# Context products of batch 0 in fp32 and at the head of the queue, value bias on VectorE, biases split later

**Profile.** One profiled execution on the slowest core, in us unless ns is written; L12 is line 12 of the kernel. 1 busy time (PEld: TensorE's weight loads), 2 busy tenths in 40 slices (PEclk: granted clock), 3 DMA queues, 4 the chain that ended last, 5 costly groups with the idle time before them and its releaser, 6 DMA issues.

```text
span 135.8 us, 2669 instructions
## 1 busy us (share of the span) xinstructions
PE 126.4 (93%) x998; PEld 119.2 (88%) x998; DVE 80.2 (59%) x202; ACT 78.2 (58%) x165; POOL 71.3 (53%) x90
## 2 busy tenths in 40 slices
PE   6959999699999999799999999999999999999980
PEld 2438998699899999699999989999989999999980
DVE  0269489779957676955796876762726412423212
ACT  0467899487576559867663684457197630356300
POOL 4113799968999969664551344362145350054600
PEclk9999999999999999999999999999999999999997
DMA  3999985000000000000000110000200000200002
GB/s 57 328 254 389 390 250 190 0 0 2 2 5 0 0 5 2 0 0 0 5 0 0 39 39 5 0 2 5 77 0 2 0 0 5 77 0 5 0 0 77
DMA packets 4721, 7.52 MB, mean 55 GB/s; under 512 B 608, under 2 KB 2720, under 8 KB 4580
## 3 DMA queue, kind: packets, MB, share of 16 engines
q1 hardware_dynamic: 4190, 7.09, 15.8%
q10 hardware_dynamic: 518, 0.25, 0.9%
HBM read 6.29 MB, written 1.05 MB: 54 GB/s over the span
## 4 chain that ended last, share of the span: by engine, by line
PE 76%; DVE 8%; ACT 6%; DMA 4%; issue 3%; POOL 2%; POOLq 0%
PE bank L1104 31%; PE bank L1117 17%; PE bank L1008 7%; PE bank L981 4%; PE bank L1068 4%; DMA kvs<-in_bias 4%; PE bank L1090 3%; PE bank L1030 2%; PE bank L971 2%; PE bank L1040 1%; PE bank L1050 1%; PE bank L1076 1%; ACT xn L422 1%; PE bank L1012 1%; DVE sc_up L789 1%
## 5 line engine op out<-in xcount | busy, mean ns | idle before, releaser
L1104 PE MATMUL bank<-xh_home,wug 128*128 128x256 f32 x384 | 49.4, 284 | 0.0
L1104 PEld LDWEIGHTS bank<-xh_home,wug 128*128 128x128 f32 x384 | 47.3, 191 | 0.2
L305 POOL TENSOR_TENSOR hs<-front,hs 128x256 fp32r<-128x256 f32 x32 | 23.7, 747 | 32.8 <-ACT hs L526 32.8
L517 ACT ACTIVATE front<-bank,vecs 128x256 f32<-128x256 f32 x32 | 15.0, 472 | 19.1 <-PE bank L1104 19.1
L809 DVE SCALAR_TENSOR_TENSOR front<-bank,sc_up,front 128x256 f32<-128x256 f32 x32 | 15.2, 480 | 16.0 <-ACT front L517 16.0
L1117 PE MATMUL bank<-wdh,hs 128*128 128x256 f32 x192 | 23.8, 284 | 0.0
L1117 PEld LDWEIGHTS bank<-wdh,hs 128*128 128x128 f32 x192 | 23.4, 191 | 0.1
L526 ACT CAST hs<-front 128x256 fp32r<-128x256 f32 x32 | 12.8, 400 | 4.5 <-DVE front L809 4.4
L1008 PE MATMUL bank<-wqkv,xT 128*128 128x256 f32 x96 | 14.5, 289 | 0.0
L1008 PEld LDWEIGHTS bank<-wqkv,xT 128*128 128x128 f32 x96 | 12.7, 189 | 0.9 <-ACT xT L429 0.5
L646 DVE BATCH_NORM_STATS2 st<-x_res 128x6 f32<-128x256 f32 x24 | 9.0, 415 | 5.3 <-DMA x_res<-in_x 5.1
(11 more groups left out here) (103 smaller groups left out, 204.9 us busy)
## 6 DMA issues: line engine op xcount, KB each, us to landing
wd_a<-in_w_d SPq DMA_DIRECT2D x1, 1024.0 KB, 9.6
front<-in_w_ug SPq DMA_DIRECT2D x2, 512.0 KB, 10.8
back<-in_w_ug SPq DMA_DIRECT2D x2, 512.0 KB, 5.3
out<-x_res SPq DMA_DIRECT2D x8, 128.0 KB, 1.9
wd_b<-in_w_qkv SPq DMA_DIRECT2D x3, 256.0 KB, 5.1
x_res<-in_x SPq DMA_DIRECT2D x1, 512.0 KB, 8.1
back<-in_ctx_t SPq DMA_DIRECT2D x1, 260.0 KB
x_res<-in_x SPq DMA_DIRECT2D x1, 256.0 KB, 6.7
```

What stands on the lines that cost most here:

```text
L305: g.tensor_tensor(hs[:, 1, n % JB, :], sg[:, n % RING, :], hs[:, 0, n % JB, :].bitcast(F32), ALU.subtract)\
L517: a.activation(sg[:, n % RING, :], B("GU", n)[:, 0:SEQ], ACT.Silu, scale=vecs[:, V_WSUG + JB + j:V_WSUG + JB + j + 1]).then_inc(s["sg"], 1)
L1104: ins = mm(dst[:, n * SEQ:(n + 1) * SEQ], wug[:, wa, k, at_col + j * P:at_col + (j + 1) * P], xh[b][:, xb, k, :], start=(i == 0), stop=(i ...
```

**Timings so far.**

| | before |
|---|---|
| time, median of 3 runs | 137.56 us (137.55 to 137.78) |
| profiled execution | 137.59 us, span 135.8 us |
| TensorE busy | 126.4 us, 93% of the span |
| VectorE, ScalarE, GpSimd busy | 80.2, 78.2, 71.3 us |
| mean granted TensorE clock | 0.993 |
| TensorE idle, 0 to 8.40 us | 1.3 us ahead of the first product on zeros, 1.4 us ahead of the first transpose |
| TensorE idle, 23.5 to 24.9 us | 1.41 us, until the first attention result |

**Computes.**

```python
x = x + attn(layernorm(x))      # q,k,v = h @ W.T + b; qp = elu(q) + 1; kp = elu(k) + 1
                                # out = (qp @ (kp.T @ v)) / (qp . sum(kp) + 1e-6) @ o_w.T + o_b
qp = ctx @ Wq.T + bq; kp = ctx @ Wk.T + bk
scores = (qp @ kp.T) * 64 ** -0.5 * layernorm(x)
x = x + softmax(where(mask, -inf, scores))
h = fwht(layernorm(x) * SU_ug); x_up, x_gate = scaled h @ W_up.T, h @ W_gate.T
x = x + scaled fwht(silu(x_gate) * x_up * SU_dp) @ W_down.T
```

**Patch.** Projections `mx`, `u(0)`, `u(1)` now stand ahead of the first transposes and scores of batch 0 right behind them, as plain fp32 products of unsplit operands (`u(0)` is a single product in place of three; batches 1 to 3 keep split scores). The context is loaded third, ahead of the QKV weights. The value bias leaves TensorE: VectorE adds it as it moves V out of its bank, in place of ScalarE's copy. The bias load is issued by ScalarE behind its first table load, and VectorE's bias split stands behind the first norm. The products on zeros are 9 and 2 in place of 19 and 3. `scale_up`, `mask_sum` and one `normalise` of norm 3 move up.

```diff
-WARM, WARM_MORE = 19, 3
+WARM, WARM_MORE = 9, 2
...
-HEAD = (("T1", 0), ("K", 0), ("mx", 0), ("V", 0), ("Q", 0), ("u", 0), ("T1", 1), ("ST", 0), ("u", 1), ("K", 1),
-        ("SC", 0), ("NUM", 0), ("V", 1), ("AT", 0), ("T1", 2), ("Q", 1), ("OUT", 0), ("ST", 1), ("K", 2), ("NUM", 1),
+HEAD = (("mx", 0), ("u", 0), ("u", 1), ("T1", 0), ("SC", 0), ("K", 0), ("V", 0), ("Q", 0), ("T1", 1), ("ST", 0),
+        ("K", 1), ("NUM", 0), ("V", 1), ("AT", 0), ("T1", 2), ("Q", 1), ("OUT", 0), ("ST", 1), ("K", 2), ("NUM", 1),
...
-        mx = sb("mx", [CTX1, 2, CTX1], F32R)
+        mx = sb("mx", [CTX1, CTX1])
...
+        u_first = eq[0:CTX1, 0:SEQ]
...
             sp.dma_start(xs[:, 0:1, :], x[:, 0:1, :]).then_inc(ld["x0"], 16)
+            sp.dma_start(xs[:, 1:2, :], x[:, 1:2, :]).then_inc(ld["x1"], 16)
+            sp.dma_start(ctxT, ctx_t).then_inc(ld["ctx"], 16)
             sp.dma_start(qkv_raw[:, 0], w_qkv[:, 0]).then_inc(ld["wk"], 16)
             sp.dma_start(qkv_raw[:, 1], w_qkv[:, 1]).then_inc(ld["wv"], 16)
             sp.dma_start(qkv_raw[:, 2], w_qkv[:, 2]).then_inc(ld["wq"], 16)
             sp.dma_start(xs[:, 2:4, :], x[:, 2:4, :]).then_inc(ld["x2"], 16)
-            sp.dma_start(ctxT, ctx_t).then_inc(ld["ctx"], 16)
             sp.dma_start(xs[:, 4:8, :], x[:, 4:8, :]).then_inc(ld["x3"], 16)
+            sp.dma_start(vecs[:, :], vec).then_inc(ld["vec"], 16)
...
-            pool.wait_ge(s["bias"], 2)
+            pool.wait_ge(s["xn1"], 2)
+            mask_sum()
+            pool.wait_ge(s["w_lo"], 3)
             ctx_lo(0)
             rstd_of(1, 1)
             shift_of(1, 1)
             ctx_lo(1)
             rstd_of(1, 2)
             shift_of(1, 2)
-            mask_sum()
...
-            act.dma_start(xs[:, 1:2, :], x[:, 1:2, :]).then_inc(ld["x1"], 16)
+            act.dma_start(wx[:, :], w_x).then_inc(ld["wx"], 16)
             act.dma_start(cst[:, 0:P], const[:, 0:P]).then_inc(ld["ident"], 16)
-            act.wait_ge(s["bias_zero"], 1)
-            act.dma_start(bias_raw[ROW_HI:BIAS_ROWS:ROW_LO, :], bias).then_inc(ld["bias"], 16)
-            act.dma_start(wx[:, :], w_x).then_inc(ld["wx"], 16)
-            act.dma_start(vecs[:, :], vec).then_inc(ld["vec"], 16)
             act.wait_ge(s["fills"], 1)
             a.activation(exp_first[:, :], mhalf[:, :], ACT.Exp)
 
-            def one_rows():
+            def bias_rows():
                 a.mul(ones[:, :], neg1[0:BIAS_ROWS, :].to_broadcast([BIAS_ROWS, HID]), -1.0).then_inc(s["ones"], 1)
+                act.wait_ge(s["bias_zero"], 1)
+                act.dma_start(bias_raw[ROW_HI:BIAS_ROWS:ROW_LO, :], bias).then_inc(ld["bias"], 16)
...
-            def mx_hi():
+            def mx_copy():
 
                 wait_full(act, "mx", 0)
-                a.mul(mx[:, 0, :], B("mx", 0)[0:CTX1, 0:CTX1], -float(CTX) ** -0.5).then_inc(s["mx_hi"], 1)
+                a.mul(mx[:, :], B("mx", 0)[0:CTX1, 0:CTX1], -float(CTX) ** -0.5).then_inc(read_of("mx", 0), 1)
+
+            def u_copy():
+                wait_full(act, "u", 0)
+                a.copy(u_first, B("u", 0)[0:CTX1, 0:SEQ]).then_inc(s["u_first"], 1)
 
             def u_hi(c):
                 wait_full(act, "u", c)
-                a.copy(ux[:, 0, c * 512:(c + 1) * 512], B("u", c)[0:CTX1, :]).then_inc(s["u_hi"], 1)
+                cols = U_COLS[c]
+                a.copy(ux[:, 0, cols], B("u", c)[0:CTX1, cols.start - c * 512:cols.stop - c * 512]).then_inc(s["u_hi"], 1)
 

...
-            def v_copy(b):
-                wait_full(act, "V", b)
-                if b == 0:
-                    act.wait_ge(s["fills"], 2)
-                if b >= 2:
-                    wait_full(act, "ST", b - 2)
-                a.copy(vx[:, b % 2, :, 0:P], B("V", b)[:, :].rearrange("p (n e) -> p n e", e=P)).then_inc(read_of("V", b), 1)
-
             def exp_q(b):
 
                 wait_full(act, "Q", b)
                 if b:
                     wait_read(act, "Q", b - 1)
+                else:
+                    wait_full(act, "SC", 0)
...
+            bias_rows()
+            mx_copy()
             bias_hi(K_COLS)
-            one_rows()
             w_hi("wk", 0)
+            u_copy()
+            u_hi(0)
             xT_hi(0)
             w_hi("wv", 1)
             w_hi("wq", 2)
-            bias_hi(VQ_COLS)
+            bias_hi(Q_COLS)
+            u_hi(1)
+            exp_k(0)
             ctx_hi(0)
-            exp_k(0)
-            mx_hi()
-            v_copy(0)
...
+            ctx_hi(1)
             negate_mean(1, 1)
-            ctx_hi(1)
             normalise(1, 1, xn)
             exp_q(0)
             negate_mean(1, 2)
             xT_hi(1)
-            u_hi(0)
+            wo_hi()
             normalise(1, 2, xn)
-            u_hi(1)
-            wo_hi()
             exp_k(1)
...
+                    normalise(3, 1, xn3)
                     pre_hi(1)
-                    normalise(3, 1, xn3)
...
+            def v_add(b):
+
+                wait_full(dve, "V", b)
+                if b == 0:
+                    dve.wait_ge(s["fills"], 2)
+                    dve.wait_ge(ld["row"], 16)
+                if b >= 2:
+                    wait_full(dve, "ST", b - 2)
+                v.tensor_tensor(vx[:, b % 2, :, 0:P].rearrange("p (i g) e -> p i g e", i=ST),
+                                B("V", b)[:, :].rearrange("p (i g e) -> p i g e", i=ST, g=FB),
+                                rows[:, 1:2, :].rearrange("p i (g e) -> p i g e", g=FB).to_broadcast([P, ST, FB, P]),
+                                ALU.add).then_inc(read_of("V", b), 1)
...
             ln_stats(1, 0)
-            bias_lo(0, K_COLS)
             normalise1(0)
             w_lo(0)
+            bias_lo(0, K_COLS)
+            u_lo(0)
             xT_lo(0)
             w_lo(1)
             w_lo(2)
-            bias_lo(1, VQ_COLS)
+            bias_lo(1, Q_COLS)
             ln_stats(1, 1)
             elu_k(0)
-            mx_lo()
+            v_add(0)
+            u_lo(1)
             ln_stats(1, 2)
+            scale_up()
             elu_q(0)
             xT_lo(1)
             dve.wait_ge(ld["cst"], 16)
             diagonal(0)
-            u_lo(0)
-            u_lo(1)
             wo_lo()
             ln_stats(1, 3)
-            scale_up()
             attend(0)
             elu_k(1)
+            v_add(1)
...
                 done(mm(dst[0:CTX1, 0:CTX1], wx[:, CTX1:2 * CTX1], wx[:, 0:CTX1], start=True, stop=True), "mx", 0)
+                warm(WARM_MORE)
 
             def project(c):
                 if c == 0:
                     wait_read(pe, "mx", 0)
+                    pe.wait_ge(ld["ctx"], 16)
                 dst = take("u", c)
-                pe.wait_ge(s["ctx_hi"], c + 1)
-                for n, (ma, cb) in enumerate(((1, 0), (0, 0), (0, 1))):
-                    if cb:
-                        pe.wait_ge(s["ctx_lo"], c + 1)
-                    ins = mm(dst[0:CTX1, :], mx[:, ma, :], ctxr[:, cb, c * 512:(c + 1) * 512], start=(n == 0), stop=(n == 2))
-                done(ins, "u", c)
+                done(mm(dst[0:CTX1, :], mx[:, :], ctxT[:, c * 512:(c + 1) * 512], start=True, stop=True), "u", c)
 
             def scores(b):
-                wait_read(pe, "u", b // 2)
+                if b == 0:
+                    pe.wait_ge(s["u_first"], 1)
+                else:
+                    wait_read(pe, "u", b // 2)
+                    pe.wait_ge(s["ctx_lo"], b // 2 + 1)
                 if b == 1:
 
                     pe.wait_ge(s["x2"], 2)
                 dst = B("SC", b) if b < ST else take("SC", b)
                 for i in range(ST):
+                    into, rows_of = dst[:, i * SEQ:(i + 1) * SEQ], slice(b * SEQ + i * P, b * SEQ + (i + 1) * P)
+                    if b == 0:
+                        ins = mm(into, ctxT[:, rows_of], u_first, start=True, stop=True)
+                        continue
                     for n, (ca, ub) in enumerate(((1, 0), (0, 0), (0, 1))):
-                        ins = mm(dst[:, i * SEQ:(i + 1) * SEQ], ctxr[:, ca, b * SEQ + i * P:b * SEQ + (i + 1) * P],
-                                 ux[:, ub, b * SEQ:(b + 1) * SEQ], start=(n == 0), stop=(n == 2))
+                        ins = mm(into, ctxr[:, ca, rows_of], ux[:, ub, b * SEQ:(b + 1) * SEQ], start=(n == 0), stop=(n == 2))
                 done(ins, "SC", b)
...
-                        mm(into, xT[:, b % 2, xb, k, i * P:(i + 1) * P], wqkv[:, wa, c, k, :], start=(n == 0), stop=False)
-                    if b == 0 and i == 0:
-                        pe.wait_ge(s["bias"], c + 1)
-                        pe.wait_ge(s["ones"], 1)
-                    ins = mm(into, ones[:, 0:P], bias_r[:, cols], start=False, stop=True)
+                        ins = mm(into, xT[:, b % 2, xb, k, i * P:(i + 1) * P], wqkv[:, wa, c, k, :], start=(n == 0),
+                                 stop=(name == "V" and n == len(X_PASSES) - 1))
+                    if name == "K":
+                        if b == 0 and i == 0:
```

(53 more changed lines are left out.)

**Predicted.** TensorE was taken to set the pace from the first key product on; 3.1 us of products, 0.5 of later bias products and 1.0 of stall make 4.6, less about 2 at the start: 135.1 us, 133.2 to 137.0 in 8 of 10.

**Effect.** The kernel now needs 1.6% less time.

The changed kernel takes 135.44 us (135.21 to 135.56) against 137.61 us; the ratio is 0.9838, 95% interval 0.9821 to 0.9855, so it is 2.2 us faster. The profiled execution has a span of 133.4 us against 135.8.

What follows compares the result with a forecast made beforehand.

Steps and rivals of the forecast that it cites:

- 3.1 us of products leave TensorE ahead of the attention transposes: From first key product to attention transposes: context projections, batch 0 scores, small weights product, four value-bias products go, 3.1 us.
- The stall is mostly `scale_up`, held up by GpSimd: Ahead of the attention transposes: TensorE's 1.41 us stall is mostly sc_up beside GpSimd's work; moving it saves 1.0 us.
- The bias is issued behind ScalarE's table load: At the start: bias issued some 2 us later, lands at 9 to 10.5 us; first key product about 2 us late.
- Value bias: 0.5 us ahead and 0.5 us behind: Around the attention transposes: four bias products of 0.12 us leave TensorE ahead, four more behind save 0.5 us.
- 4.6 us less about 2: Whole kernel: 4.6 us saved against a start about 2 us late, given as net 2.5 us.

**Why the prediction was right on the time and wrong on most of its reasons.**

The forecast was 135.1 us and the kernel takes 135.44 us, 2.2 us under 137.61. The main cause is the order of small instructions on VectorE and ScalarE, of which the forecast had one half: with `scale_up` alone moved the kernel before ran at ratio 0.9913, 1.20 us less, and with VectorE's `diagonal(2)` moved from ahead of the softmax of batch 1 to behind the third query elu, and norm 3's normalise swapped ahead of the weight split on ScalarE, it ran at 0.9930, 0.96 us less. The sum of the two runs is 2.16 us of the measured 2.2. The value bias gives another 0.6 us, and the context part (the fp32 products at the head, their load order, `mask_sum`, fewer products on zeros) costs about as much: without it, and with all the rest, the kernel ran at 134.76 us, ratio 0.9798 against 0.9838.

- *3.1 us of products leave TensorE ahead of the attention transposes, all of it counted.* This step failed: about 0.5 us of it came. From the first transposes to the attention transposes the changed kernel takes 14.71 us, the one with the context products left in place 14.93 us, only 0.22 us more, and the four value-bias products ahead, put back into the changed kernel, show 0.25 us. With the context products in place and `scale_up` out of the way TensorE waited only 0.42 us in that stretch, at its end; in the changed kernel it waits 0.91 us for the second norm and 1.13 us for the first division. In four kernels the attention transposes began 3.44 or 3.45 us after ScalarE's exponential of key 1 (23.50 after 20.06, 22.96 after 19.52, 23.43 after 19.98, 24.01 after 20.56): exponential, mask bias of 1.9 us and division are in series, the last because it writes into the tile that holds the mask bytes, and TensorE's products beside them are free up to that length. A stall in the trace of before, 1.41 us at this very point, said already that another engine ended this stage; the sum took off both the stall and the products ahead of it, but where an engine waits at the end of a stage, less work for it in that stage lengthens the wait.
- *The stall is mostly `scale_up`, held up by GpSimd; 1.0 us of it saved.* Right in mechanism, a little low: in the kernel before it ended at 23.46 us, right behind GpSimd's addition on weights (23.43), and moved alone it gave 1.20 us, its own time falling from 1.49 to 0.13 us. In the whole change TensorE still waits 1.13 us at that point, because its own work shrank.
- *The bias is issued behind ScalarE's table load, lands at 9 to 10.5 us, and the first key product is 2 us late, at 11.7 us.* This step failed as well. The load was issued at 2.06 us while the table load (1.96 to 3.24 us) was running, was split at 7.47 us, and the first key product began at 10.07 us, 0.3 us late. What delays the start is another thing: two fp32 projections hold TensorE from 7.05 to 8.79 us, and the first transposes begin 0.76 us later than in the kernel without the context part (8.03 us), where they follow on the products on zeros. The sum also slips by 0.1 us: 4.6 us less about 2 is 2.6, not 2.5.
- *Value bias: 0.5 us ahead and 0.5 us behind.* Half right. With those products put back into the changed kernel it was 0.65 us slower (0.9885 against 0.9838), not 0.96; the rest disappears in waits.
- *Nothing forecast for norm 3.* Missing. The swap of one normalise alone made the kernel 0.45 us slower (ratio 1.0033); together with `diagonal(2)` out from ahead of the softmax it ran 0.96 us faster. The trace of before held both signs, 0.74 us of TensorE's wait at 55.24 us and 2.10 us of VectorE's at 48.40 us.

A gain counted too high (3.1 us of products, of which 0.5 came), a loss counted too high (2 us at the start, of which 0.3 came) and one term left out (0.96 us) came out near each other. The range held by errors that cancel, which is luck.

What stays open: how the 0.55 us that the context part costs splits between its load order, the projections ahead of the first transposes and the context split on GpSimd was read from traces, not tried one by one, nor were the products on zeros. `diagonal(2)` was not moved without the swap, so it may be worth all of their 0.96 us, and no run has these two and `scale_up` together with nothing else. The share of the value bias in the kernel before is what is left of 134.76 us when the other two are taken off, 0.0202 - 0.0087 - 0.0070 = 0.0045 of 137.5 us, 0.6 us, and includes a narrower bias load.

**What to carry to other kernels.**

Don't add a stall at the end of a stage to the work ahead of it on the same engine: find the chain on the other engines that ends the stall (here one start on ScalarE plus 3.44 us), and price only what lies on it. In engines that work their lists in order, look first for small instructions in bad places, one held up by a neighbour or one that waits for TensorE with urgent work behind it; here moving the first kind gave 1.20 us, and moving the second, with a swap beside it, 0.96 us. A swap that loses alone can be harmless or better beside another move, so test such moves together and each apart. And look at why a link of such a chain waits: here the division waited only because it writes where the mask bytes lie; whether another tile would free it was not tried.

**What the runs showed of the hardware.**

In three traces a VectorE instruction with two inputs in SBUF, `sc_up`, ended only when GpSimd's running instruction ended, though it is very short by itself. In the kernel before, GpSimd's addition on weights, then VectorE's `sc_up`:

```profile
20.58 2.85 POOL L294 TENSOR_TENSOR wd_b<-wd_a 128x1024 f32<-128x1024 f32 x1
```

```profile
21.97 1.49 DVE L789 TENSOR_TENSOR sc_up<-vecs 128x8 f32<-128x8 f32 x1
```

They end at 23.43 and 23.46 us. In the changed kernel GpSimd's context split ends at 16.70 us and `sc_up` at 16.74, with 0.36 us, and with the value bias put back the two end at 17.19 and 17.22 us, with 0.91 us for `sc_up`; with no GpSimd instruction of this kind beside it, it took 0.13 us.

```profile
15.44 1.26 POOL L272 TENSOR_TENSOR hs<-back,hs 65x512 fp32r<-65x512 f32 x1
```

The Trainium skill, "SBUF — State Buffer", section "SBUF: two separate sides", states this as an exclusive lock: of a VectorE instruction with two SBUF inputs and a GpSimd instruction that reads SBUF, the one that starts first has the shared ports for its whole instruction and the other is blocked. By that rule `sc_up` should end right behind GpSimd's instruction, and the three pairs of ends above, 0.03 to 0.04 us apart, agree.

A DMA issue in ScalarE's program did not wait for the table load and activations ahead of it: in the changed kernel it started at 2.06 us, with the table load running from 1.96 us and two activations that stand ahead of it still to come (3.25 and 3.37 us). In the kernel before, where two other issues and a semaphore wait stood ahead of it, it started at 1.94 us, right after the memset it waited for (to 1.93 us).

A plain fp32 product cost TensorE no less than three products of fp32r halves: two projections of 512 columns took 1.74 us (7.05 to 8.79), 0.87 us each, against 0.69 and 0.70 us for the three split ones in the run without the context part. The Trainium skill, "FP8 and Floating Point Precision", section "TensorE Precision Notes", gives true fp32 four passes through the array; four against three would be 0.92 to 0.93 us, an estimate, near the 0.87 measured. What the fp32 form spares is the splitting on the other engines.
